# Projecting the queries of two batches at a time, already transposed, and doubling them through DRAM

## What was changed

Q of batches 2 to 15 is projected transposed (channels on the partitions), two batches at a time (256 columns). The inputs are laid out by the host: x of a pair with its last 32 channels four times (`xq`), and `W_q` with even and odd channels as two sets of 80 columns and the same fourfold last rows (`wq4`). Once, `wq4` is split into rounded parts (`wq4_hi`) and residues (`wq4_lo`); for each pair, x is split by ScalarE, VectorE and GpSimd (`xq_split`). Five f32r products then make one half (x = 0 or 1) of a pair: the first 128 channels take four (hi hi, lo hi, hi lo, lo lo), and the last 32 take one, in which the four copies hold the four combinations. ScalarE rounds the result into `qT_split`, VectorE forms the residue, and two DMAs store it in DRAM (`q_d`), each row twice; one DMA then loads `q_stack` of a batch. The transposes of Q and the copies into the stack remain only for batches 0 and 1. The channels in the splits of K and Q are ordered by pairs, so that the stacks keep matching. Four windows before the last two also leave the loop and are unrolled.

```diff
@@ buffers
+        wq4_sb = sb("wq4_sb", [128, 2, 2, CH])
+        wq4_hi = sb("wq4_hi", [128, 2, 2, CH], F32R)
+        wq4_lo = sb("wq4_lo", [128, 2, CH], F32R)
+        xq_sb = sb("xq_sb", [128, 2, 2 * S])
+        xq_split = sb("xq_split", [128, 3, 2 * S], F32R)
+        qT_split = sb("qT_split", [CH, 2, 2, 2, S], F32R)
...
@@ windows
-            with eng.Fori(2, B // 2 - 1) as i:
+            with eng.Fori(2, B // 2 - 3) as i:
                 for p in range(2):
                     window(i * 2 + p, p, i, None)
-            for w in range(B - 2, B):
+            for w in range(B - 6, B):
                 window(w, w % 2, w // 2, w)
...
+        def projects_q(w, p, i):
+
+            return w != 0 and has_pair(i + 1 + p, w)
+
+        def splits_x(w, p, i):
+
+            return w == 1 or (w != 0 and p == 0 and has_pair(i + 2, w))
...
@@ SyncE (DMA queue)
+            sp.dma_start(wq4_sb[:, :, :, :], wq4).then_inc(s_wq4_in, 16)
+            sp.dma_start(xq_sb[:, :, :], xq[1]).then_inc(s_xq_in, 16)
...
+            def x_load(m):
+
+                wait(sp, s_xq_lo, m - 1)
+                wait(sp, s_xq_mix, m - 1)
+                sp.dma_start(xq_sb[:, :, :], xq[m]).then_inc(s_xq_in, 16)
+
+            def q_stores(m):
+
+                wait(sp, s_qT_hi, 2 * m)
+                wait(sp, s_qT_lo, 2 * m)
+                for x in range(2):
+                    sp.dma_start(q_d[m * 2 + x].rearrange("g (m a c) s -> (g m) a (c s)", a=2, c=4),
+                                 qT_split[:, x, :, :, :].bitcast(F32).rearrange("p x c s -> p (x c s)").unsqueeze(
+                                     1).broadcast_to([CH, 2, 4 * S])).then_inc(s_q_store[x], 16)
...
-                    wait(sp, s_q_mm, b + 1)
-                    sp.dma_start(xT_sb[p][:, :, :], xT[b + 2]).then_inc(s_xT_in[p], 16)
+                if w == 0:
+                    x_load(2)
+                if has(w, ahead=1) and w != 0:
+
+                    if w == 1:
+                        q_stores(1)
+                    wait(sp, s_q_store[n], 16 * (i + p))
+                    wait(sp, s_ctx_mm, b + 2)
+                    sp.dma_start(q_stack[n][:, :, :].bitcast(F32),
+                                 q_d[b + 1].rearrange("g r s -> r g s")).then_inc(s_q_load[n], 16)
...
+                if p == 1 and has_pair(i + 3, w):
+                    x_load(i + 3)
...
+                if p == 0 and w != 0 and has_pair(i + 1, w):
+                    q_stores(i + 1)
...
@@ GpSimd
+            def xq_residue(m):
+
+                wait(pool, s_xq_hi, m)
+                pool.tensor_tensor(xq_split[:, 2, :], xq_sb[:, 0, :], xq_split[:, 0, :], ALU.subtract).then_inc(s_xq_lo, 1)
...
@@ ScalarE
+            def xq_rounded(m):
+
+                wait(act, s_xq_in, 16 * m)
+                act.activation(xq_split[:, 0:2, :], xq_sb[:, :, :], ACT.Copy).then_inc(s_xq_hi, 1)
+
+            def qT_rounded(m, x):
+
+                wait(act, s_qT_mm, 2 * m - 1 + x)
+                act.activation(qT_split[:, :, x, 0, :], pb[0:CH, 2 * S:4 * S].rearrange("p (b s) -> p b s", s=S),
+                               ACT.Copy).then_inc(s_qT_hi, 1)
+
+            act.wait_ge(s_wq4_in, 16)
+            act.activation(wq4_hi[:, :, :, :], wq4_sb[:, :, :, :], ACT.Copy, scale=SCALE).then_inc(s_wq4_hi, 1)
+            xq_rounded(1)
...
-                    if g == 3 and has(w) and has(w, ahead=1):
+                    if g == 3 and w == 0:
...
-                    if g == 4 and has(w) and has(w, ahead=1):
+                    if g == 4 and w == 0:
...
+                    if g == (3 if w == 1 else 0) and projects_q(w, p, i):
+                        if p == 1:
+                            wait(act, s_q_store[0], 16 * (i + 1))
+                            wait(act, s_q_store[1], 16 * (i + 1))
+                        qT_rounded(i + 1 + p, 1 - p)
+                    if g == 0 and splits_x(w, p, i):
+                        wait(act, s_qT_mm, 2 * (next_pair(w, i) - 1))
+                        xq_rounded(next_pair(w, i))
...
@@ VectorE
             dve.wait_ge(s_fill, 2)
+            dve.wait_ge(s_wq4_hi, 1)
+            dve.scalar_tensor_tensor(out=wq4_lo[:, :, :], in0=wq4_sb[:, 0, :, :], scalar=SCALE, in1=wq4_hi[:, 0, :, :],
+                                     op0=ALU.mult, op1=ALU.subtract)
+            for lo in (32, 96):
+                rows = slice(lo, lo + 32)
+                dve.scalar_tensor_tensor(out=wq4_hi[rows, 1, :, :], in0=wq4_sb[rows, 1, :, :], scalar=SCALE,
+                                         in1=wq4_hi[rows, 1, :, :], op0=ALU.mult, op1=ALU.subtract).then_inc(s_wq4_lo, 1)
+
+            def xq_mixed(m):
+
+                wait(dve, s_xq_hi, m)
+                dve.tensor_tensor(xq_split[64:128, 1, :], xq_sb[64:128, 1, :], xq_split[64:128, 1, :],
+                                  ALU.subtract).then_inc(s_xq_mix, 1)
+
+            xq_mixed(1)
+
+            def qT_residue(m, x):
+
+                wait(dve, s_qT_hi, 2 * m - 1 + x)
+                dve.tensor_tensor(qT_split[:, :, x, 1, :], pb[0:CH, 2 * S:4 * S].rearrange("p (b s) -> p b s", s=S),
+                                  qT_split[:, :, x, 0, :], ALU.subtract).then_inc(s_qT_lo, 1)
...
-                    if g == 2 and has(w, ahead=1):
+                    if g == 2 and w == 0:
...
+                    if w == 0 and g in (3, 4):
+                        qT_residue(1, g - 3)
+                    if g == (4 if w == 1 else 2) and projects_q(w, p, i):
+                        qT_residue(i + 1 + p, 1 - p)
+                    if g == (1 if w == 1 else 3) and splits_x(w, p, i):
+                        xq_mixed(next_pair(w, i))
...
@@ TensorE
+            def project_q(m, x):
+
+                wait(pe, s_xq_lo, m)
+                wait(pe, s_xq_mix, m)
+                wait(pe, s_qT_lo, 2 * m - 2 + x)
+                if isinstance(m, int) and m == 1:
+                    pe.wait_ge(s_wq4_lo, 2)
+                steps = ((wq4_hi[:, 0, x, :], 0), (wq4_lo[:, x, :], 0), (wq4_hi[:, 1, x, :], 1), (wq4_hi[:, 0, x, :], 2),
+                         (wq4_lo[:, x, :], 2))
+                for k, (weights, piece) in enumerate(steps):
+                    mm = pe.matmul(pb[0:CH, 2 * S:4 * S], weights, xq_split[:, piece, :], start=(k == 0),
+                                   stop=(k == len(steps) - 1))
+                mm.then_inc(s_qT_mm, 1)
...
+                            if w not in (0, 1):
+                                wait(pe, s_q_load[p], 16 * i)
...
-                    if g == (1 if w == 0 else 0) and has(w, ahead=1):
-
-                        if w == 0:
-                            pe.wait_ge(s_kd0_4, 64)
+                    if w == 0 and g in (2, 3):
+                        wait(pe, s_qlo, 2)
+                        project_q(1, g - 2)
+                    if g == (3 if w == 1 else 0) and projects_q(w, p, i):
+                        wait(pe, s_final, b - 3)
+                        if w == 1:
+                            pe.wait_ge(s_st4, 2)
+                        project_q(i + 1 + p, 1 - p)
+                    if g == 1 and w == 0:
+
+                        pe.wait_ge(s_kd0_4, 64)
...
-                    if g == 2 and has(w, ahead=1):
+                    if g == 2 and w == 0:
```

More of the change, by code:

```diff
@@ L112, in xattn_program @@
         v_stage = sb("v_stage", [T, C])
-        k0_split = sb("k0_split", [TOK, H, D, 2, 2], F32R)
-        k_split = sb("k_split", [TOK, H, D, 2], F32R)
-        q_split = sb("q_split", [S, H, D, 2, 2], F32R)
+        k0_split = sb("k0_split", [TOK, H, D // 2, 2, 2, 2], F32R)
+        k_split = sb("k_split", [TOK, H, D // 2, 2, 2], F32R)
+        q_split = sb("q_split", [S, H, D // 2, 2, 2, 2], F32R)
         k_stack = sb("k_stack", [128, KT, TOK])
@@ L225, in xattn_program @@
         s_wq = sem("s_wq")
+        s_wq4_in = sem("s_wq4_in")
+        s_wq4_hi = sem("s_wq4_hi")
+        s_wq4_lo = sem("s_wq4_lo")
+        s_xq_in = sem("s_xq_in")
+        s_xq_hi = sem("s_xq_hi")
+        s_xq_lo = sem("s_xq_lo")
+        s_xq_mix = sem("s_xq_mix")
+        s_qT_mm = sem("s_qT_mm")
+        s_qT_hi = sem("s_qT_hi")
+        s_qT_lo = sem("s_qT_lo")
+        s_q_store = two(sem, "s_q_store")
+        s_q_load = two(sem, "s_q_load")
         s_ctx_mm = sem("s_ctx_mm")
@@ L270, in xattn_program, with pairs, k_rows, k0_rows @@
         block = ctx.enter_context(nc.Block())
[L272 to L279, removed]
+        M = H * D // 2
+        def pairs(cols):
+            return cols.rearrange("t (m x) -> t m x", x=2)
+        def k_rows(split, a):
+            return split.rearrange("t h d a x -> t (h d) a x")[:, :, a, :]
+        def k0_rows(a):
+            return k0_split[:, :, :, :, :, :].rearrange("t h d a x c -> t (h d) a x c")[:, :, a, :, :]
+        def k_doubled(cols):
+            r = pairs(cols)
+            return r.unsqueeze(3).broadcast_to([r.shape[0], M, 2, 2])
+        def q_rows(c):
+            return q_split[:, :, :, :, :, :].rearrange("t h d a x c -> t (h d) a x c")[:, :, :, :, c]
```

(93 more changed lines are left out.)

15 lines of the change are left out of this document (8 added, 7 removed).

## The program it belongs to

```python
q   = heads(x @ W_q)
k_t, v_t = heads(text @ W_k), heads(text @ W_v)
probs_t  = softmax(q @ k_t.T * 8 ** -0.5)
text_out = probs_t @ v_t
k_ip, v_ip = heads(ip @ W_k_ip), heads(ip @ W_v_ip)
qsem  = l2norm(probs_t @ text)                  # per head: 128 x 256
fused = q @ k_ip.T * 8 ** -0.5 + 0.5 * qsem @ l2norm(ip).T
ip_out = (softmax(fused) * spatial_mask) @ v_ip
out = (text_out + ip_out) @ W_out + b_out + x
```

## Baseline

| | |
|---|---|
| median of 3 runs | 213.69 us (213.62 to 214.6) |
| span of the profiled execution | 212.1 us |
| TensorE busy | 204.3 us, 96% |
| VectorE busy | 181.0 us, 85% |
| ScalarE busy | 169.0 us, 80% |
| GpSimd busy | 149.3 us, 70% |
| granted TensorE clock, mean | 0.996 |
| DMA | 27.45 MB, mean 129 GB/s |

### Its profile

How to read it: one execution, slowest core, us unless ns; L and a number is a source line. 1 busy time by engine, 2 the same in 40 slices (tenths; PEclk the granted TensorE clock), 3 DMA queues, 4 the chain that set the end, 5 groups by cost and what they waited for, 6 DMA issues and landing times.

```text
span 212.1 us, 6904 instructions
## 1 busy us (share of the span) xinstructions
PE 204.3 (96%) x1589; PEld 191.7 (90%) x1589; DVE 181.0 (85%) x1147; ACT 169.0 (80%) x554; POOL 149.3 (70%) x255
## 2 busy tenths in 40 slices
PE   7898999999999999999999999999999999998984
PEld 8877989999999999999999999999999999987972
DVE  4547798989979797979989797979899797999893
ACT  2548979898979888888979798888889698887721
POOL 6125018298896969697896969696987969697870
PEclk9999999999999999999999999999999999999998
DMA  5624363838373564637384645536283746442101
GB/s 134 148 68 116 65 192 76 226 66 236 68 218 92 157 161 120 189 89 216 60 233 82 195 115 154 152 106 199 55 245 72 205 106 174 98 125 65 46 5 46
DMA packets 41580, 27.45 MB, mean 129 GB/s; under 512 B 8513, under 2 KB 39898, under 8 KB 41562
## 3 DMA queue, kind: packets, MB, share of 16 engines
q1 hardware_dynamic: 40922, 26.81, 48.3%
q10 hardware_dynamic: 640, 0.43, 0.8%
HBM read 10.06 MB, written 1.43 MB: 54 GB/s over the span
## 4 chain that ended last, share of the span: by engine, by line
PE 82%; DVE 5%; POOL 4%; SPq 3%; ACT 2%; issue 2%; DMA 1%; POOLq 0%; DVEq 0%
PE main_ps L974 15%; PE main_ps L976 15%; PE probsT_ps L956 14%; PE pa L946 9%; PE score_ps L1010 8%; PE pb L1038 4%; PE pb L1050 3%; PE pa L1066 2%; SPq L378 2%; PE main_ps L891 2%; POOL rnorm L511 2%; PE pa L886 2%; PE pa L1058 2%; DVE junk L734 1%; PE probsT_ps L886 1%
## 5 line engine op out<-in xcount | busy, mean ns | idle before, releaser
L629 ACT ACTIVATE probs<-score_ps,negmax 128x124 f32<-128x124 f32 x320 | 92.2, 399 | 2.1 <-DVE negmax L799 1.9
L734 DVE CUSTOM_DVE_ANT_0 junk<-main_ps,probs 128x124 f32<-128x124 f32 x320 | 77.7, 280 | 2.0 <-PE main_ps L976 1.5
L974 PE MATMUL main_ps<-main_rhs,probsT 124*128 124x137 f32 x320 | 64.3, 282 | 0.7 <-DVE small L736 0.6
L976 PE MATMUL main_ps<-main_rhs,probsT 124*128 124x137 f32 x320 | 63.3, 279 | 0.0
L511 POOL TENSOR_TENSOR rnorm<-clamped,exponent 128x20 f32<-128x20 f32 x15 | 53.1, 3543 | 1.1 <-DVE clamped L719 1.1
L799 DVE TENSOR_REDUCE negmax<-score_ps 128x4 f32<-128x496 f32 x80 | 53.0, 663 | 0.0
L597 ACT ACTIVATE probsT<-probsT_ps 124x512 f32<-124x512 f32 x80 | 49.7, 621 | 4.0 <-PE probsT_ps L956 3.9
L974 PEld LDWEIGHTS main_ps<-main_rhs,probsT 124*128 124x128 f32 x320 | 49.0, 190 | 1.8 <-issue 1.4
L976 PEld LDWEIGHTS main_ps<-main_rhs,probsT 124*128 124x128 f32 x320 | 48.7, 188 | 0.0
L956 PE MATMUL probsT_ps<-ident_sb,probs 128*124 128x128 f32 x320 | 48.0, 272 | 0.0
L956 PEld LDWEIGHTS probsT_ps<-ident_sb,probs 128*124 128x124 f32 x320 | 38.4, 139 | 5.8
(11 more groups left out here) (162 smaller groups left out, 320.5 us busy)
## 6 DMA issues: line engine op xcount, KB each, us to landing
main_rhs<-g_stage SPq DMA_DIRECT2D x16, 660.0 KB, 4.1
vrep<-vip_d SPq DMA_DIRECT2D x13, 320.0 KB, 3.5
k_diag<-k_stack SPq DMA_DIRECT2D x60, 48.0 KB, 2.2
ctxT_sb<-ctxT SPq DMA_DIRECT2D x16, 124.0 KB, 3.3
k_diag<-k_stack SPq DMA_DIRECT2D x60, 32.0 KB, 2.0
xT_sb<-xT SPq DMA_DIRECT2D x16, 80.0 KB, 2.5
xn_sb<-xn SPq DMA_DIRECT2D x15, 80.0 KB, 2.3
out<-out_sb SPq DMA_DIRECT2D x15, 80.0 KB, 3.7
```

Source lines behind the costliest of these rows:

```text
L629: last = act.activation(probs[p][:, h, :], score_ps[(p * G + g) % 2][:, j * TOK:j * TOK + T], ACT.Exp, bias=negmax[p][:, h:h + 1])
L734: dve.tensor_tensor_reduce(junk[:, 2 * r + a, :], u, probs[wb][:, h, :], 1.0, 0.0, ALU.mult, ALU.add, norm2[wb][:, h:h + 1])
L974: pe.matmul(main_ps[r][:, 0:MAIN], probsT[mp][:, 2 * r, :], blk[:, RW - MAIN:RW], start=True, stop=True)
L976: pe.matmul(main_ps[r][:, MAIN:2 * MAIN], probsT[mp][:, 2 * r + 1, :], blk[:, 0:MAIN], start=True, stop=True).then_inc(s_main, 1)
```

## Timing with the edit

The edit cost 11.5% of the run time.

The changed kernel takes 239.3 us as the median of 4 runs (236.98 to 241.01), against 213.66 us for the kernel before: a ratio of 1.115, 95% interval 1.109 to 1.121. It is slower by 25 us. One of the four runs of this kernel, of the control and of the last experiment lies over 1.5% above the fastest of its kernel; it is left out of the ratios but not of the medians, which it raises by 0.4 to 0.7 us. The profiled execution has a span of 235.1 us, 23.0 us more than before.

What follows compares the result with a forecast made beforehand. TensorE was taken as the bound: 213.7 - 2.8 (TensorE's gain) + 1.2 (start) + 0.3 (trip through DRAM) = 212.4, taken as 212.1 us for freed shared banks; range 209.3 to 216.5 us.

Steps and rivals of the forecast that it cites:

- the trip through DRAM: Store and load of the stacks: about 0.65 MB more per batch, most of 11.8 us available, 0.3 us added.
- its other terms: TensorE gains 2.8 us, the start loses 1.2 us; freed shared banks bring the sum from 212.4 to 212.1 us.
- The rival: Store behind the 660 KB load, ScalarE waiting 0.6 us every second batch, products at 0.19 us: 217 us; slower overall 0.32.
- The start: Before VectorE's first row maximum: splitting the weights and first pair of x loses 1.2 us after the slack.
- VectorE changes little: Per-batch work on VectorE: little change, and neither it nor ScalarE becomes the limit.
- The price of the products: Five packed f32r products of 256 columns on TensorE: 0.14 to 0.16 us each, 0.75 us per batch, 10.5 us in all.
- the gain: TensorE over batches 2 to 15: 13.3 us removed, 10.5 us added, so 2.8 us gained.
- the removed products: Projection of Q and its transposes on TensorE, batches 2 to 15: about 0.95 us per batch, 13.3 us in all.

Runs made afterwards that it cites:

- the control: The changed kernel with its loop over windows 4 to 9 written out, nothing else: 240.93 us, ratio 1.119 to the kernel before.
- the last experiment: The changed kernel, loop written out, with two split-Q buffers, stores issued before the block diagonal and VectorE's instructions reordered, trip through DRAM kept: 224.55 us, ratio 1.043.

## Review

### Why the prediction was wrong

**The measured cause.** The kernel got slower, from 213.7 to 239.3 us, mostly because the store of the projected Q is issued late and ScalarE waits for it. SyncE issues its transfers in order, and the stores stood behind eight issues of the block diagonal (5.1 us), one for K and the load of `main_rhs`. In one window, the stretch of 11.8 us in which TensorE works off one batch, Q was ready at 73.36 us, its store was issued at 81.31 and landed after 4.9 us, and ScalarE may not write the single buffer until then: 14.3 us of waiting in five windows, which grew by 13.9 us together. With the stores issued ahead of the block diagonal, and nothing else changed against the same kernel with its loop written out, the time fell from 240.9 to 226.3 us; with two buffers instead it fell to 228.0 us.

**The step that failed: the trip through DRAM has most of a batch's 11.8 us, and costs 0.3 us.** From this and its other terms the prediction got 212.1 us, a little faster than before. It weighed bytes, 0.65 MB more per batch at a DMA share of 0.56, and left out the issue time of SyncE's queue. This transfer was issued when the next window had begun. The whole trip cost 17.7 us (223.3 us with it left out, against 240.9 with the loop written out alone), and 7.8 us were left of it even with two buffers, early stores and a better order of VectorE, now with TensorE waiting for the block diagonal (7.0 us in its loads and 4.3 us in its products between 60 and 180 us). The Trainium skill, "DMA: Bandwidth & Descriptors", under "Issuing engines are not separate DMA queues", says that issuing from several engines saves only the sequencer's time, usually small beside the DMA itself. For the small transfers of this trace one issue is not so small, 0.59 us against 2.0 to 2.4 us to landing, and eight in a row filled the queue for 5.1 us, longer than any one of them took to land; that sum was most of what the store waited for. No run issued the stores from another engine.

**The rival was the right mechanism, but priced too low.** As the strongest way to slower the prediction named this very wait, the store behind the 660 KB load and ScalarE not allowed to overwrite, with 0.6 us in every second batch and products at 0.19 us instead of 0.15, and 217 us. These terms add up to about 219 us (4.2 us for seven waits and 2.8 us for 70 products on top of 212.4), still 20 us too low: the wait was 2.55 to 3.72 us. It was set by the queue's issue times, not by the load of `main_rhs`, whose issue took 0.66 us.

**The clock gave a little on top.** In the worst of the five windows, 15.8 us long, TensorE stood for 2.77 us, and behind this gap the granted clock was 0.50 from 62.0 to 63.4 us, the lower of the levels 1.2 and 2.4 GHz, with a mean of 0.89 over the window; pairs of products there started 0.46 us apart instead of 0.23. One more of the five windows, 15.0 us long, had a mean of 0.89, the other three 1.00. These two were 0.7 to 1.8 us longer than the other three, the longest one partly because its wait was longer (3.72 us against 2.55 to 2.75). With the wait removed by two buffers the granted clock was 1.00 in every window.

**The start was mis-sized.** The prediction saw the splitting of the weights and of x ahead of VectorE's first row maximum and priced it at 1.2 us. Window 1 started 3.7 us later than before and took 2.9 us more: 6.6 us. The splitting was the smaller part of it. The first maximum came 2.1 us later (15.51 instead of 13.38 us), but the second only 0.5 us (16.17 instead of 15.66). The rest of window 0 is ten new products, 1.3 us, and TensorE's waits of 0.27 and 1.31 us for VectorE's residues of Q; in window 1 TensorE waited 1.79 and 1.49 us behind VectorE. VectorE itself stood in front of work that ScalarE had not done five times, for 1.45 to 1.70 us. In four of them its part stood one group behind ScalarE's, and ScalarE's stood behind the exponents of that group; the first was the rounding of the weights. The prediction did not look at this order. With the trip left out, moving only VectorE's instructions took the kernel from 223.3 to 216.7 us; window 1 fell from 14.4 to 11.3 us, while the two waits for the residues in window 0 stayed, and window 1 still started 2.45 us later than before the change.

**"VectorE changes little" failed in every second window.** The residue takes 0.41 us in place of 0.48, but the mixed part of x adds 0.4 to 0.7 us in even windows, ahead of the sum that TensorE's output transposes wait for. Without the trip those windows took 12.6 us against 11.8 before, with VectorE busy for 11.42 us of 12.62. Moved behind the last maximum of the window it left 12.1 to 12.2 us.

**The price of the products held, but the gain did not arrive.** Five packed products of 256 columns took 0.67 us against the 0.75 forecast. Yet no window in the steady middle was shorter than before by more than 0.05 us, not even with the trip left out and the better order (11.8 to 12.2 against 11.83 us). The removed transposes of Q had stood ahead of the output transposes and the output projection, where they covered VectorE's sum and copy; in their place TensorE waits 0.26 us for that copy in every window of the middle, about as much as the change saves TensorE in a window: 0.28 us, the 0.95 us that the prediction had for the removed products less the measured 0.67 us of the new ones. This is read from the traces and not tested by a run. Removed work counts only as far as nothing was hidden behind it. The Trainium skill, "Trainium Kernel Development and Optimization", under "Performance Expectations", calls matmul busy time a bad metric for how close a kernel is to roofline, because matmuls are pipelined. In this case it hid one thing more: TensorE was busy for 60.00 of 60.00 us before the change, which did not show that VectorE's chain was less than 0.3 us behind it.

### What to carry to other kernels

Before a transfer is added to a queue, list the queue's issues in order with their times: what counts is when the new one can be issued and when the next writer of its source wants to go on, not its bytes. A consumer on another engine should stand at least as many groups behind its producer as the producer's own in-order work needs, and new work should not stand ahead of a chain that the limiting engine waits for. When an engine is fully busy, ask for each piece taken away what other engine's work it was covering.

### What the runs showed of the hardware

- Issuing a small transfer of the block diagonal (32 or 48 KB) took SyncE's queue 0.59 us in the median; eight took 5.1 us of a window of 11.8 us. The issue of the 660 KB load took 0.66 us. The time of an issue was not fixed: right behind the two stores of Q the eight took 7.59 us, and the longest single one 2.6 us.
- The store of 320 KB to DRAM landed after 4.9 us in the median, the load of as many bytes back after 3.6 us. The Trainium skill, "Perfetto Trace Analysis", under "DMA Instruction — HWDGE (DVE, Sync)", says that the completion waits for the write to be confirmed, which can take long, above all when the target is HBM; the store agrees, though the two also differ in their packets, and no run took that apart.
- Packed f32r products of 256 columns with weights of 80 columns started 0.13 us apart on average, the f32 products of 137 columns beside them 0.12 us apart (0.23 us for a row of two).
